# Mixture of experts: three scattered stores in flight, spare rows split by block, rows loaded four blocks ahead, and the first batch's results read back in parts

**Profile.** One profiled execution on the slowest core, in us unless ns is written; L12 is line 12 of the kernel. 1 busy time (PEld: TensorE's weight loads), 2 busy tenths in 40 slices (PEclk: granted clock), 3 DMA queues, 4 the chain that ended last, 5 costly groups with the idle time before them and its releaser, 6 DMA issues.

```text
span 1896.7 us, 31630 instructions
## 1 busy us (share of the span) xinstructions
PE 1629.1 (86%) x9546; PEld 1358.2 (72%) x9546; DVE 1248.5 (66%) x2797; ACT 973.1 (51%) x2046; POOL 654.2 (34%) x725
## 2 busy tenths in 40 slices
PE   3577777888899999999999978999999999658884
PEld 2445444777788788888888877788888888546673
DVE  6677474688965666666666666666666666577564
ACT  3454344445533476666666545566666665433332
POOL 5133336434333333222322123232222221544542
PEclk9789788899999999999999989999999999779897
DMA  3000001200010500000000000000000000422233
GB/s 106 1 1 1 1 1 45 62 17 8 5 21 1 151 23 24 4 19 22 22 22 0 6 18 23 24 24 22 0 22 22 22 6 0 136 71 76 92 113 128
DMA packets 78319, 64.53 MB, mean 34 GB/s; under 512 B 16592, under 2 KB 72640, under 8 KB 78224
## 3 DMA queue, kind: packets, MB, share of 16 engines
q1 hardware_dynamic: 74480, 53.08, 9.7%
q0 software_dynamic: 3744, 10.26, 1.5%
HBM read 44.89 MB, written 18.43 MB: 33 GB/s over the span
## 4 chain that ended last, share of the span: by engine, by line
PE 60%; DVE 16%; issue 7%; DMA 5%; ACT 5%; DVEq 3%; POOL 3%; SPq 1%; POOLq 0%; ACTq 0%
PE psum L53 9%; PE psum L55 9%; PE psum L54 9%; PE psum L1687 6%; DMA moe_results<-moe_y,moe_xrow 4%; PE psum L1700 3%; PE psum L1677 3%; PE psum L1679 3%; PE psum L1678 3%; PE psum L1701 3%; PE psum L1708 3%; DVE table_leaves L589 2%; DVE mamba_conv_sum L1127 2%; DVE mamba_mixed L1149 2%; POOL moe_slots_x L2167 1%
## 5 line engine op out<-in xcount | busy, mean ns | idle before, releaser
L1888 POOL TENSOR_SCALAR attn_probs<-attn_probs,attn_inverse 128x128 f32<-128x128 f32 (+7 forms) x256 | 191.3, 747 | 544.3 <-DVE attn_inverse L1839 544.2
L1756 ACT ACTIVATE attn_pt_hi<-psum 128x512 fp32r<-128x512 f32 (+3 forms) x384 | 185.2, 484 | 183.2 <-PE psum L1687 182.3
L1761 ACT ACTIVATE attn_probs<-attn_probs,attn_neg_max 128x128 f32<-128x128 f32 (+7 forms) x256 | 198.4, 775 | 133.8 <-DVE attn_neg_max L1811 131.6
L1807 DVE TENSOR_TENSOR attn_pt_lo<-psum,attn_pt_hi 128x512 fp32r<-128x512 f32 (+3 forms) x384 | 211.8, 553 | 42.9 <-ACT attn_pt_hi L1756 39.3
L1687 PE MATMUL psum<-ident,attn_probs 128*128 128x128 f32 x1152 | 193.5, 278 | 15.5 <-DVE x_tok L1847 11.9
L1811 DVE CUSTOM_DVE_ANT_0 attn_probs<-psum,attn_mask 128x128 f32<-128x128 f32 (+7 forms) x256 | 192.8, 754 | 20.3 <-PE psum L1679 10.8
L1700 PE MATMUL psum<-attn_pt_hi,attn_v_hi 128*128 128x512 f32 (+3 forms) x384 | 161.2, 420 | 21.8 <-DVE attn_pt_lo L1807 12.5
L1687 PEld LDWEIGHTS psum<-ident,attn_probs 128*128 128x128 f32 x1152 | 139.9, 142 | 40.0 <-issue 12.7
L1677 PE MATMUL psum<-attn_k_hi,attn_q_hi 128*128 128x512 f32 (+3 forms) x384 | 133.8, 348 | 2.6 <-DVE attn_neg_max L1811 2.4
L417 POOL TENSOR_TENSOR gated_h_lo<-gated_hidden,gated_h_hi 128x512 fp32r<-128x512 f32 x56 | 79.6, 1422 | 161.0 <-ACT gated_h_hi L402 161.0
L1701 PE MATMUL psum<-attn_pt_lo,attn_v_hi 128*128 128x512 f32 (+3 forms) x384 | 134.5, 350 | 0.0
(11 more groups left out here) (382 smaller groups left out, 4883.5 us busy)
## 6 DMA issues: line engine op xcount, KB each, us to landing
moe_slots_x<-attn_z_raw SPq DMA_DIRECT2D x2, 2967.0 KB, 17.7
moe_xrow<-moe_slots_x SPq DMA_DIRECT2D x46, 129.0 KB, 2.1
attn_qkv_raw<-in_L_attn_W_Q_dram SPq DMA_DIRECT2D x32, 128.0 KB, 2.2
attn_qkv_raw<-in_L_attn_W_K_dram SPq DMA_DIRECT2D x32, 128.0 KB, 2.4
attn_qkv_raw<-in_L_attn_W_V_dram SPq DMA_DIRECT2D x32, 128.0 KB, 2.5
attn_wo_raw<-in_L_attn_W_O_dram SPq DMA_DIRECT2D x16, 256.0 KB, 3.0
moe_weights_raw<-_L_ffn_gate_up_proj_dram SPq DMA_DIRECT2D x8, 512.0 KB, 5.9
x_in<-_attn_hidden_states_dram SPq DMA_DIRECT2D x4, 512.0 KB, 5.4
```

Of the source, the lines that this page charges most:

```text
L1761: act.activation(probs_view(e), probs_view(e), ACT.Exp, bias=stat(neg_max, e), scale=-1.0, accum_out=stat(sums, e)).then_inc(exp_done, 1)
L1807: dve.tensor_tensor(lo, work_view(e), hi.bitcast(F32), ALU.subtract).then_inc(work_done, 1)
L1888: pool.tensor_scalar(probs_view(e), probs_view(e), stat(inverse, e), 1.0, ALU.mult, ALU.mult).then_inc(probs_ready, 1)
```

**Starting point.**

- time before, median of 3 runs: 1896.71 us (1896.68 to 1897.39)
- the profiled execution: span 1896.7 us; the three timed runs lie at this span or within 0.7 us of it
- busy share: PE 86%, DVE 66%, ACT 51%, POOL 34%
- expert loop: first rows loaded at 1654.7 us, last store issued at 1878.8 us
- chain of the last end, whole span: PE 60%, DVE 16%, issue 7%, DMA 5%, ACT 5%, DVE's queue 3%, POOL 3%
- stores of results (L2478): 46, 2.5 us each from issue to landing (median)
- loads of rows (L2299): 46, 129 KB, 2.1 us to landing (median)

**Computes.**

```python
logits = h @ router_weight.T + router_bias
top_vals, top_idx = jax.lax.top_k(logits, 2)
top_w = jax.nn.softmax(top_vals, axis=-1)
gate_up = jnp.einsum('th,ehj->etj', h, gate_up_proj) + gate_up_proj_bias[:, None, :]
gate, up = jnp.minimum(gate_up[..., ::2], 7.0), jnp.clip(gate_up[..., 1::2], -7.0, 7.0)
act = (up + 1.0) * gate * jax.nn.sigmoid(gate * 1.702)
expert_out = jnp.einsum('eti,eih->eth', act, down_proj) + down_proj_bias[:, None, :]
out = jnp.einsum('te,eth->th', scores, expert_out)      # scores: top_w at top_idx, else 0
```

**Modification.**

- `store(n)` no longer waits for the stores before it. `y_stored` becomes three semaphores, one for each buffer of `moe_y`; ACT waits for the store of block m - 3 before it writes block m's result, as before.
- Blocks in flight together would write the same spare rows. So there are `SPARES` = 3 x 128 of them: block j's unused slots point to the third j mod 3. `fill_slots` writes them with 6 DMAs in place of 2 (the same bytes, each from a source shifted by two words), and POOL makes 3 row numberings (`iota`) in place of 1. True rows start at 384, not 128.
- `XR`, `XS` are 10, 4, not 6, 2: rows are loaded four blocks ahead, and a load waits for the store of block n - 10.
- The reads of the first batch's results go in four parts behind the loads of blocks 30, 31, 32 and 33.

```diff
-    XR, XS, YR, OR = 6, 2, 3, 4
+    XR, XS, YR, OR = 10, 4, 3, 4
...
-    y_stored = sem("y_stored")
+    y_stored = [sem(f"y_stored_{n}") for n in range(YR)]
+
+    def stored(n):
+
+        return y_stored[n % YR], 16 * (n // YR + 1)
...
             if n >= XR:
-                sp.wait_ge(y_stored, 16 * (n - XR + 1))
+                sp.wait_ge(*stored(n - XR))
...
-        def load_back(b):
-            sp.wait_ge(y_stored, 16 * (b + 1) * J)
-            for p in range(PARTS):
-                for c in range(2):
-                    if b:
-                        sp.wait_ge(added, p + 1)
-                    sp.dma_start(*back_of(b, c, p)).then_inc(back_loaded[p], 16)
+        def load_back(b, p):
+            if p == 0:
+                for n in range((b + 1) * J - YR, (b + 1) * J):
+                    sp.wait_ge(*stored(n))
+            for c in range(2):
+                if b:
+                    sp.wait_ge(added, p + 1)
+                sp.dma_start(*back_of(b, c, p)).then_inc(back_loaded[p], 16)
...
             load(n)
-            if n == BACK_FROM:
-                load_back(0)
-        load_back(1)
+            if 0 <= n - BACK_FROM < PARTS:
+                load_back(0, n - BACK_FROM)
+        for p in range(PARTS):
+            load_back(1, p)
...
                 if m >= YR:
-                    act.wait_ge(y_stored, 16 * (m - YR + 1))
+                    act.wait_ge(*stored(m - YR))
...
             pool.wait_ge(y_ready, n + 1)
-            if n:
-                pool.wait_ge(y_stored, 16 * n)
             at = xrow[:, n % XR, D:D + 1].bitcast(I32)
             pool.indirect_dma_start(r.results[b][:, :], bass.IndirectOffsetOnAxis(ap=at, axis=0), y[:, n % YR, :],
-                                    None).then_inc(y_stored, 16)
+                                    None).then_inc(y_stored[n % YR], 16)
...
-        sp.wait_ge(r.zeros_ready, 2)
+        sp.wait_ge(r.zeros_ready, 1 + SPARES)
         for b in range(BATCH):
-            sp.dma_start(r.slots_x[b].rearrange("(j p) d -> p j d", p=P),
-                         zeros[:, 0:ROW].unsqueeze(1).to_broadcast([P, J, ROW])).then_inc(r.zeroed, 16)
+            blocks_of = r.slots_x[b].rearrange("(j p) d -> p j d", p=P)
+            for k in range(SPARES):
+                sp.dma_start(blocks_of[:, k::SPARES, :],
+                             zeros[:, 2 * k:2 * k + ROW].unsqueeze(1).to_broadcast([P, len(range(k, J, SPARES)), ROW])
+                             ).then_inc(r.zeroed, 16)
```

More of the change, by code:

```diff
@@ L1768, in handle @@
                 if b == 0 and kind == "start":
-                    act.wait_ge(routing.zeroed, 16 * BATCH)
+                    act.wait_ge(routing.zeroed, 16 * BATCH * SPARES)
                 act.sem_inc(s.wait_over, 1)
@@ L1902 @@
 ROW = D + 2
+SPARES = 3
 class Routing:
@@ L1923, in moe_routing @@
     r.slots_x = [nc.dram_tensor(f"moe_slots_x_{b}", (J * P, ROW), F32).ap() for b in range(BATCH)]
-    r.results = [nc.dram_tensor(f"moe_results_{b}", (P + 2 * SEQ, D), F32).ap() for b in range(BATCH)]
+    r.results = [nc.dram_tensor(f"moe_results_{b}", (SPARES * P + 2 * SEQ, D), F32).ap() for b in range(BATCH)]
     router_raw, router_b = sb("router_raw", [P, KD, EXPERTS]), sb("router_b", [P, EXPERTS])
@@ L1975, in fill_slots @@
     def fill_slots(sp, zeros):
-        sp.wait_ge(r.zeros_ready, 2)
+        sp.wait_ge(r.zeros_ready, 1 + SPARES)
         for b in range(BATCH):
-            sp.dma_start(r.slots_x[b].rearrange("(j p) d -> p j d", p=P),
-                         zeros[:, 0:ROW].unsqueeze(1).to_broadcast([P, J, ROW])).then_inc(r.zeroed, 16)
+            blocks_of = r.slots_x[b].rearrange("(j p) d -> p j d", p=P)
[3 more added lines that the diff above has]
+                             ).then_inc(r.zeroed, 16)
     def zeros_gpsimd(pool, zeros):
-        pool.memset(zeros[:, 0:ROW], 0.0).then_inc(r.zeros_ready, 1)
+        pool.memset(zeros[:, 0:ROW + 2 * SPARES - 2], 0.0).then_inc(r.zeros_ready, 1)
         pool.wait_ge(r.zeros_ready, 1)
-        pool.iota(zeros[:, D:D + 1].bitcast(I32), pattern=[[0, 1]], base=0, channel_multiplier=1).then_inc(r.zeros_ready, 1)
+        for k in range(SPARES):
+            pool.iota(zeros[:, D + 2 * k:D + 2 * k + 1].bitcast(I32), pattern=[[0, 1]], base=k * P,
+                      channel_multiplier=1).then_inc(r.zeros_ready, 1)
     def load_bias(sp, a):
@@ L1995, in consts_gpsimd @@
         pool.iota(lane_i[:, :], pattern=[[0, 1]], base=0, channel_multiplier=1).then_inc(r.consts_made, 1)
-        pool.iota(token_i[:, :, :], pattern=[[SEQ, 2], [P, TB]], base=P, channel_multiplier=1).then_inc(r.consts_made, 1)
+        pool.iota(token_i[:, :, :], pattern=[[SEQ, 2], [P, TB]], base=SPARES * P, channel_multiplier=1).then_inc(r.consts_made, 1)
         pool.memset(restart[:, :, :], 1.0).then_inc(r.consts_made, 1)
@@ L2157, in tag_rows @@
             if b == 0:
-                pool.wait_ge(r.zeroed, 16 * BATCH)
+                pool.wait_ge(r.zeroed, 16 * BATCH * SPARES)
         else:
@@ L2282, in back_of @@
     def back_of(b, c, p):
-        at = P + c * SEQ + p * 2 * P
+        at = SPARES * P + c * SEQ + p * 2 * P
         return back[c][:, 2 * p:2 * p + 2, :], r.results[b][at:at + 2 * P, :].rearrange("(t p) d -> p t d", p=P)
```

**Estimate beforehand.** Most of the expert loop was taken to go at the pace of a store and its landing, with PE stalls for rows. Gains 2.0 + 3.0 + 0 + 16.3 + 1.5 = 22.8 us off 1896.7 gave 1873.9 us, 8-in-10 range 1867 to 1881.

**After the run.** The edit saved 1.2% of the run time.

The changed kernel took 1873.1 us (median of 4 runs, 1871.1 to 1873.8), the kernel before beside it 1896.7 us (1896.6 to 1897.4): a ratio of 0.9878, with a 95% interval of 0.9866 to 0.9890. The forecast was 1873.9 us. The execution profiled after has a span of 1872.0 us (it was timed at 1873.8).

A forecast was written before the change was run, and what follows sets the result against it.

The forecast's parts named there:

- (a): Start of the expert loop, before gate 1: loading rows 2 and 3 ahead of the weights gains 2.0 us.
- (b): Early blocks: rows 6, 7 and 8 no longer wait for stores 0, 1 and 2; gains 3.0 us.
- (c): POOL's scatters, store of block 12 to bias product of block 20: 32.2 us stay, no gain.
- (d): Blocks 21 to 45 without the store's wait: 71.6 us in place of 87.9, a gain of 16.3 us.
- (e): End of the loop: the last store no longer waits for store 44's landing; gains 1.5 us.
- (f): Added iotas on POOL and slot-fill DMAs in attention: cost nothing, with some 4 us to spare.
- Rival 3: Early iterations give all of PE's waits back as the clock of 0.71 rises: 5.4 us more, 1868.5; chance 0.08.
- 1: First batch's reads still starve PE or hold up stores: gain some 6 us smaller, 1879.9; chance 0.13.
- 2: Early iterations give nothing back, absorbed by DVE's work and the routing: 5.0 us less, 1878.9; chance 0.12.
- 4: Blocks 21 to 45: DVE held by POOL's stores, gain there falls to 2.6 us, total 1887.6; chance 0.04.
- 5: Stores still land one by one, at 3.24 us a block: 1883.1 us; chance 0.03.
- 6: Slower: the six fills in attention land later and delay the next weights; 1916.3 us at three times as long; chance 0.02.

The follow-up runs named there:

- after, again: The changed kernel unaltered, timed once more as yardstick on another group's chip: 1870.8 us.
- loads only: The kernel before with row rings of ten and four (rows four blocks ahead), its stores still one after another: 1889.3 us, ratio 0.9969.
- stores only: The changed kernel with the old row rings (6 and 2) and the first batch's reads in one run: 1889.0 us, ratio 0.9967.
- Own rows ahead: The changed kernel with POOL's own-expert rows made three blocks ahead, in a ring of six, row ring cut to eight: 1873.2 us, ratio 0.9873.
- reads in one run: The changed kernel with the first batch's eight reads in one run again, behind the load of block 30: 1872.5 us, ratio 0.9885.

**Why the prediction was right.**

The mechanism was right, and nearly all terms. That the total was right to 0.8 us is luck in part. The profiled gain from gate 0 to the end is 234.79 - 209.66 = 25.1 us, 2.3 more than the sum of 22.8. The medians differ by 23.6 only, but in the next group by 25.1 (after, again): they scatter by more than the forecast was off. Nor was the base a time: in the changed kernel the span lies 1.8 us below the time of its own execution (1872.0 and 1873.8), and 1.7 or 1.8 in every experiment, so the span of 1896.7 before probably belongs to an execution some 1.8 us above the median.

- **(a), 2.0 us.** 9.33 to 7.24 is 2.1, and 2.8 by its own undoing. Taking DVE's idle time (2.01) and not PE's wait (5.64) was right.
- **(b), 3.0.** 3.3. The first wait gave nothing, as forecast (gate 5 6.30 us behind gate 4 before, 6.29 after); gates 6, 7 and 8 gained 0.7, 2.1 and 0.5. It came from the ring of ten alone: with loads only it is all there, with stores only none.
- **(c), 0.** The stretch from the store of block 12 to the bias product of block 20 is 32.3 us (it was 32.2). Own rows ahead shows that it is GpSimd's work, not only the order of it: the last scatter is issued at the same distance from gate 0.
- **(d), 87.9 to 71.6.** 71.3. The pace of 2.92 read off two bias products stood: 2.88 to 2.91 up to gate 33. The combines cost 0.42 each, not 0.38. The clock is 1.00 throughout, as forecast. One reading was rough: before, the stores from 1826 to 1861 didn't all start 3.24 us apart. Their landings took 2.49 to 3.69 us, and the starts lie 3.50 apart in the mean. The term took the measured 87.9 us and so isn't touched.
- **(e), 1.5.** 1.5: gate 45 to the last store went from 8.79 to 7.27 us. What is behind it took 18.45 us in place of 17.94: open, and within what the runs scatter there (24.1 to 25.7 us from gate 45 on, in kernels with free stores).
- **(f), 0.** The six fills took 6.1 to 16.7 us to land and ACT started 0.13 us later.

**What was missed** is 2.3 us between the bias product of block 20 and gate 21. The windows of the kernel before, with a row of its timeline, and then those of the one after, in the same columns as above:

```profile
1772.00:1775.00 3.00, 1.45 (x10) 0.97 (x9) 2.06 (x6) 1.55 (x4) 2.30 (x3) 0.98 0.40 131
1775.00:1778.00 3.00, 3.00 (x10) 2.43 (x11) 0.20 (x1) 0.00 (x0) 1.41 (x2) 0.58 0.24 88
1778.00:1781.00 3.00, 2.45 (x14) 2.08 (x14) 2.01 (x6) 1.55 (x4) 1.41 (x2) 0.85 0.30 90
...
1779.94 0.33 PE L2345 MATMUL psum<-ident,moe_xrow 128*128 128x128 f32 x1 [0.55 <-DMA moe_xrow<-moe_slots_x]
```

```profile
1769.00:1772.00 3.00, 1.95 (x10) 1.54 (x10) 0.81 (x2) 0.52 (x2) 2.60 (x5) 1.00 0.29 102
1772.00:1775.00 3.00, 3.00 (x21) 2.69 (x20) 2.32 (x7) 1.40 (x4) 2.65 (x3) 1.00 0.78 223
```

Before, PE was busy 1.45 of 3 us, waiting for a row and for `moe_own` (0.94), and then block 20 went at the lower of its two levels: 0.58. Now the clock is 1.00 from 1769 us on. (The changed kernel has a stretch at the lower level as well, 0.51 in 1765 to 1769, behind 4.4 us without a matmul, and the kernel before has one like it, 0.50 in 1769 to 1772; what is gone is the second one, in block 20.) Block 20 needs 1.93 us from bias product to gate where it needed 2.90, and gate 21 comes 2.89 after gate 20, not 4.25; 0.55 of that was one more wait for a row, so some 1.8 us are the clock's, by the sum; no run changed the clock alone. Rival 3 had a clock that rises when PE pauses less, but at the head of the loop, where it rose from 0.71 to 0.79 and DVE stayed the bound. The Trainium skill has this as a pattern, page TensorE: Matmul & The Clock Gate, section "HAM oscillation — how this bites in real kernels": work that keeps waiting for transfers starts its next piece at the low clock and pays beyond the wait. These rows agree, with 0.58 behind 1.45 us busy in 3, though the longer of the two waits was for POOL and not for a transfer.

**The rivals.** 1 is refuted by reads in one run: with four blocks in hand eight reads cost nothing. But its cost was real with a ring of six and rows two blocks ahead (6.03 us). 2 and 3: (b) gave 3.3, not 0 and not 4.8. 4: DVE's operations with two SBUF inputs kept 0.43 to 0.45 us while the stores ran beside them (gate 21 to 45), and blocks 2.89 us. By the rule weighed in the prediction DVE could have paid; the trace shows POOL paying, 1.05 to 1.24 us a store where the last two, with DVE nearly idle, took 0.96. 5: no pace of 3.24 is left. 6: see (f).

**Where the reasoning was thin.** The sum took its terms as each other's neighbours and (d) as one term, "when neither store nor row is late". It didn't ask what each edit would do alone, and my theories for those runs were all off: 10 to 13 us or at least 19 for the stores against 6.3 measured, 13 or under 4 for the loads against 5.9, 3 to 6 for the reads against 0. Two waits in one loop cover each other: take one, and the other sets the pace. These runs came behind the forecast of the total, so it stood on the pace of one pair of blocks, and no experiment had shown yet that both waits had to go.

**What to carry to other kernels.**

When two waits take turns as the last to end, the gain of removing both is read from the pace of a stretch in which neither is there, and neither alone will give its half. The size of a ring counts twice, as room and as a wait: here the ring of ten brought nearly all that four blocks of look-ahead seemed to bring. Before moving a step on a busy engine, list everything that comes later on its list on every other engine: own tiles three blocks ahead and scatters spread further each only moved the stall.
